# Last block's pieces in a place of their own in the score ring, and the first of two expert groups between a step's scores and its product with V

## The chip, the cores and the metric

One Trainium2 chip with eight cores. Each core runs the same program on one batch element (4096 tokens of 1024 features). The metric is the device time in microseconds of the slowest core. Times of the parts come from one profiled execution, which has the span of every core.

## The reference

```python
x = L0_attn_x                                   # (8, 4096, 1024) f32
xn = layernorm(x)
# attention, one head as wide as the model
Q = xn @ Wq.T + bq ; K = xn @ Wk.T + bk ; V = xn @ Wv.T + bv
attn = softmax(Q @ K.T / sqrt(1024))
# experts: each token goes to the one of 8 with the largest score
chosen = argmax(xn @ gate_w.T)
out = x + attn @ V + (xn + xn @ expert_w[chosen].T)
```

## The kernel before

**The stages.** A first stage (to about 320 us) computes the normalised x, its transpose KT (bf16, kept in SBUF), V and the transformed queries, and stores V and the queries in DRAM. The second stage is attention, over 16 blocks of 256 queries. A block has 16 pairs of key tiles (2 x 128 keys), so there are G = 256 score groups. From 161 steps on, the expert product runs beside attention.

**TensorE's order** is written out in the last loop of the program, over steps `gi`. A step issues: `scores(gi)`, 16 matmuls of 128x256 into the PSUM bank pS0 or pS1; at certain steps a small thing (`lsum`, the row sums of a block; `rowmax_t` and `shift_t`, transposes for the row maximum and for the shift); `pv(gi - 20)`, the product of the probabilities of 20 steps ago with V, eight matmuls of 128x512 into pA and pB; and `groups_at(gi)`, the expert groups of this step. Steps 256 and later have no scores.

**The expert groups.** The tokens are sorted by expert into NCT = 39 tiles of 128 rows. Tile ct has three groups, n = 3 ct + k. With k = 0 the gathered rows xg are transposed into pL (8 small matmuls); ScalarE empties pL to xgT. With k = 1 and k = 2 xgT is multiplied with half of the expert's weights wx (8 matmuls of 128x512 into pL); ScalarE empties pL to a half of ys. There is one bank pL for all groups, so each waits until ScalarE has emptied the one before. `group_step(n) = 161 + (9 n) // 10`: 117 groups in 105 steps, with two groups in each of the twelve steps 161, 170, 179, 188, 197, 206, 215, 224, 233, 242, 251 and 260. Their first groups are 0, 10, 20, ..., 110; those of 161, 188, 215 and 242 have k = 0.

**ScalarE's order** is written by half steps (dd = gi // 2) and isn't changed. In the iteration dd it does: at dd % 8 == 2 `o_evict`, which empties pA and pB of a finished block to o_sb (it waits for the block's last `pv`); then `g_evict` for the groups of step 2 dd - 1; `copy(2 dd)` of the scores to the ring; an exponential; `g_evict` for the groups of step 2 dd; `copy(2 dd + 1)`; an exponential. So for step 179, the emptying of its groups stands behind `o_evict`, which waits for `pv(159)` of the same step, and for step 260 that of group 109 (step 259) stands behind it too.

**POOL's queue** issues for each tile, in order: at times `o_add` of a block (it waits for the scatters in flight to land, then adds o_sb to the output in DRAM), the gather of rows of tile ct + 2, the two gathers of weights of ct + 2 (each once the half of tile ct is multiplied), and the scatter of ys, which adds to the output in DRAM, and which waits for the last `o_add` to land (`b_st`). The first half of a tile is emptied only when the scatter two tiles back has landed.

**The end.** `final_last` on VectorE takes the last block's four quarters straight from PSUM as `pv` delivers them (`pe_z`), scales them, adds the bias, and writes them to o_sb; POOL adds each to the output as it comes. o_sb is still the source of the transfer of the block before, so VectorE waits for that first (`b_st >= 32 * s`).

**The ring** holds the scores in 20 slots of 2 KB per partition, from 152 KB on; group g uses slot g % 20. Slots 0 to 3 are last used by groups 240 to 243.

Of the kernel before, what the change touches and what calls it, by code (L numbers as in the profile page):

```python
# [7 lines left out]
F32 = mybir.dt.float32  # L8
# [6 lines left out]
D = 1024  # L15
# [18 lines left out]
def build_nc(S=4096):  # L34
# [4 lines left out]
    G = HP * NQS  # L39
# [32 lines left out]
    with contextlib.ExitStack() as _es:  # L72
# [3 lines left out]
        def sem(name):  # L76
            return _es.enter_context(nc.semaphore(name))

        def at(name, shape, dt, kb):
            return nc.alloc_sbuf_tensor_at(name, shape, dt, offset=int(kb * KB) - 64)  # L80
# [48 lines left out]
        o_sb = at("o_sb", [128, 2 * D], F32, 136)  # L129
        bvb = at("bvb", [128, D], F32, 144)  # L130
        ring = at("ring", [128, NRING * 512], F32, 152)
        gx = [at("gx0", [128, D], F32, 192), at("gx1", [128, D], F32, 196),
              at("gx2", [128, D], F32, 200), at("gx3", [128, D], F32, 148)]
        qb1 = at("qb1", [128, NDC * 256], BF16, 204)
# [38 lines left out]
        b_st = sem("b_st")  # L173
# [16 lines left out]
        ac_e = sem("ac_e")  # L190
# [39 lines left out]
        with contextlib.ExitStack() as _ps:  # L230
# [7 lines left out]
            pO = [pA, pB]  # L238
# [18 lines left out]
            def kp(g):  # L257

                s, h = divmod(g, HP)
                return h if s % 2 == 0 else HP - 1 - h  # L260
# [13 lines left out]
            def group_step(n):  # L274
                return EST + (n * 9) // 10

            def groups_at(st):
                return [n for n in range(NGR) if group_step(n) == st]
# [97 lines left out]
            def _(g):  # L376
# [72 lines left out]
                def o_add(s, n_y):  # L449

                    for p in range(2):
                        if n_y > p:
                            g.wait_ge(st_y[p], 16 * ((n_y - p + 1) // 2))
                    if s == NQS - 1:
                        for k in range(4):
                            q, h = divmod(k, 2)
                            i = 2 * s + q
                            g.wait_ge(dv_y, 2 * s + k + 1)
                            g.wait_ge(st_t[i % 4], 16 * (i // 4 + 1))
                            g.dma_start(out_h[i * 128:(i + 1) * 128, h * 512:(h + 1) * 512],  # L460
                                        o_sb[:, k * 512:(k + 1) * 512],
                                        accum_op=Alu.add).then_inc(b_st, 16)
                        return
                    g.wait_ge(dv_y, 2 * s + 2)
                    for q in range(2):
                        i = 2 * s + q
                        g.wait_ge(st_t[i % 4], 16 * (i // 4 + 1))
                        g.dma_start(out_h[i * 128:(i + 1) * 128, :],
                                    o_sb[:, q * D:(q + 1) * D],
                                    accum_op=Alu.add).then_inc(b_st, 16)  # L470
# [36 lines left out]
                for i in range(NT):  # L507
# [7 lines left out]
                    if i % 3 < 2 and n_w < NPC:  # L515
                        w_cast(n_w)
                        n_w += 1
                o_add(n_o, 0)
                n_o += 1
                g.wait_ge(dv_sl, 1)  # L520
# [29 lines left out]
            def _(v):  # L550
# [137 lines left out]
                def final_last():  # L688

                    s = NQS - 1  # L690
                    v.wait_ge(pe_l, s + 1)
                    v.reciprocal(linv[:], pM[:, 448:450])
                    v.wait_ge(b_st, 32 * s)
                    v.drain()
                    for k in range(4):
                        q, h = divmod(k, 2)
                        v.wait_ge(pe_z, k + 1)
                        v.scalar_tensor_tensor(
                            o_sb[:, k * 512:(k + 1) * 512], pO[q][:, h * 512:(h + 1) * 512],
                            linv[:, q:q + 1], bvb[:, h * 512:(h + 1) * 512],  # L700
                            op0=Alu.mult, op1=Alu.add).then_inc(dv_y, 1)

# [343 lines left out]
            def _(t_):  # L1046
# [32 lines left out]
                def qproj(w, dt):  # L1079
                    k = 8 * w + dt  # L1080
                    if k >= 2:
                        t_.wait_ge(ac_q, k - 1)
                    for dc in range(NDC):
                        mm = t_.matmul(q_bank(w, dt),  # L1084
                                       m_sb[:, dc * D + dt * 128:dc * D + (dt + 1) * 128],
                                       KT_v[:, dc, w * 512:(w + 1) * 512],
                                       start=(dc == 0), stop=(dc == NDC - 1))
                    mm.then_inc(pe_q, 1)
# [62 lines left out]
                def scores(gi):  # L1151
                    s = gi // HP
                    if gi % HP == 0:
                        t_.wait_ge(ld_q[s % 2], 16 * (s // 2 + 1))
                    if gi >= 2:
                        t_.wait_ge(ac_c, gi - 1)
                    else:
                        t_.wait_ge(ac_q, 8 * NW - 8)
                        t_.wait_ge(ac_t, NT)
                    for kk in range(2):  # L1160
                        k = 2 * kp(gi) + kk
                        for dc in range(NDC):
                            mm = t_.matmul(pS[gi % 2][:, kk * 256:(kk + 1) * 256],  # L1163
                                           KT_v[:, dc, k * 128:(k + 1) * 128],
                                           qb[s % 2][:, dc * 256:(dc + 1) * 256],
                                           start=(dc == 0), stop=(dc == NDC - 1))
                    mm.then_inc(pe_s, 1)
# [95 lines left out]
                for gi in range(G + LAG + 4):  # L1263
                    if gi < G:
                        scores(gi)
                    if gi < NDC:
                        if gi == 0:
                            t_.wait_ge(ac_v, NT)
                        qproj(NW - 1, gi)
                    if HP - NT // 4 <= gi < HP:  # L1270
                        cterm(gi - HP + NT // 4)
                    if gi >= 39 and (gi - 39) % HP == 0 and gi < G + 16:
                        lsum((gi - 39) // HP)
                    if gi == G - 1 + LAG:
                        lsum(NQS - 1)
                    if 0 <= gi - LAG < G:
                        pv(gi - LAG)
                    if gi >= HP and gi % HP == 0 and gi // HP <= NQS:
                        rowmax_t(gi // HP - 1)
                    if gi >= HP and gi % HP == 1 and gi // HP <= NQS:  # L1280
                        shift_t(gi // HP - 1)
                    if gi == 4 * NT + 1:
                        count()
                    if 140 <= gi < 156 and gi % 2 == 0:
                        for t in range(4):
                            invert(2 * (gi - 140) + t)
                    for n in groups_at(gi):
                        group(n)

    return nc  # L1290
# [63 lines left out]
```

## Time and profile before

| | us |
|---|---|
| median of 3 runs | 1419.08 |
| the runs | 1418.25 to 1419.78 |
| the profiled execution | 1419.29 |
| its span, core 3, the slowest | 1417.7 |
| spans of the cores | 1404.9 to 1417.7 |
| TensorE busy (core 3) | 1342.9, 95% |
| VectorE, ScalarE, POOL busy | 66%, 44%, 22% |

The span runs from the first to the last instruction of a core. The profile's times are those of core 3 if nothing else is said. Busy TensorE time rests on modelled ends of the matmuls: the recorded end of the last of a group lies somewhat behind the point at which the next may start. In a timeline, one line is one or several like instructions: start in us, length in us, engine, line of the kernel, operation, result and operands, count, and in brackets how long the engine had been idle and what released it.

### The profile page before, as it was taken

Reading aid. Unit: us, or ns where it says so; the run is one execution under the profiler, and the core shown is the slowest. Engines: PE = TensorE matmul, PEld = TensorE weight load, DVE = VectorE, ACT = ScalarE, POOL = GpSimd, SP = SyncE. Lnnn points to the kernel's source line nnn. Section 1 sums busy time; section 2 is a strip of 40 time slices with the busy share of each in tenths; the row PEclk is TensorE's granted clock in tenths of the full one; section 3 lists DMA queues with packets and bytes.
Section 4 is the critical chain, followed back from the end, with each engine's and each line's share of the span. In section 5 each row is a group of like instructions: output and inputs, shape, how many; then the busy total and the mean of one; then the engine's idle time right before and its main releaser. Section 6 shows DMA issues by size and latency. Waiting matters only on the chain.

```text
span 1417.7 us, 25764 instructions; the slowest of 8 cores (1404.9 to 1417.7 us)
## 1 busy us (share of the span) xinstructions
PE 1342.9 (95%) x9042; PEld 827.6 (58%) x9042; DVE 937.2 (66%) x1325; ACT 617.8 (44%) x903; POOL 311.6 (22%) x352
## 2 busy tenths in 40 slices
PE   4879999999999999999999999999999999999995
PEld 1434444458666666666666666666666666666642
DVE  0489998826889999999998984343434443434363
ACT  0656666533444444444443334344443434444341
POOL 5011110001101111010110103333333333343331
PEclk9989999999999999999999999999999999999998
DMA  9959996527977668686683525696978778778657
GB/s 153 268 143 225 235 232 209 171 75 169 250 215 210 187 167 233 168 218 185 161 212 112 172 77 147 164 240 143 256 191 189 198 173 247 213 178 223 157 116 152
DMA packets 80013, 263.57 MB, mean 186 GB/s; under 512 B 16015, under 2 KB 16271, under 8 KB 75792
## 3 DMA queue, kind: packets, MB, share of 16 engines
q0 software_dynamic: 47616, 154.72, 48.2%
q1 hardware_dynamic: 32272, 107.20, 24.8%
q8 instruction: 76, 1.25, 0.4%
q14 instruction: 49, 0.40, 0.1%
HBM read 255.83 MB, written 95.94 MB: 248 GB/s over the span
## 4 chain that ended last, share of the span: by engine, by line
PE 81%; DMA 5%; DVE 4%; DVEq 3%; ACT 3%; issue 2%; POOL 1%; another core or an unknown queue 0%; ACTq 0%; POOLq 0%; SPq 0%
PE pS L1163 27%; PE pB L1193 13%; PE pA L1193 12%; PE pL L1258 9%; PE pS L1084 7%; PE pA L1066 4%; PE pB L1066 3%; DMA vr<-s_V 2%; DMA wk_b<-wk 2%; DVEq L622 2%; DVE junk L571 1%; PE pL L1247 1%; DMA out<-ys,perm_u 1%; PE pS L1074 1%; DVE lacc L626 1%
## 5 line engine op out<-in xcount | busy, mean ns | idle before, releaser
L1163 PE MATMUL pS<-qb,KT 128*128 128x256 bf16 x4096 | 489.0, 273 | 1.0 <-ACT qt_sb L941 1.0
L1163 PEld LDWEIGHTS pS<-qb,KT 128*128 128x128 bf16 x4096 | 397.8, 98 | 87.2 <-issue 2.0
L995 ACT ACTIVATE ring<-pS 128x512 f32<-128x512 f32 x256 | 152.9, 597 | 423.8 <-PE pS L1163 400.9
L1193 PE MATMUL pA<-vr,pr 128*128 128x512 bf16 x1020 | 303.7, 379 | 3.3 <-DMA vr<-s_V 2.8
L1193 PE MATMUL pB<-vr,pr 128*128 128x512 bf16 x1020 | 304.2, 380 | 2.4 <-ACT o_sb L1012 2.2
L643 DVE TENSOR_TENSOR em<-em,ring 128x1024 f32<-128x1024 f32 x96 | 117.7, 1226 | 245.9 <-ACT ring L995 221.6
L1004 ACT ACTIVATE pr<-ring,consts 128x512 bf16<-128x512 f32 x256 | 182.1, 714 | 1.4 <-DVE ring L615 1.4
L571 DVE SCALAR_TENSOR_TENSOR junk<-gx,mv,gwb 128x1024 bf16<-128x1024 f32 x128 | 159.4, 1283 | 32.5 <-ACT ring L995 24.7
L1193 PEld LDWEIGHTS pB<-vr,pr 128*128 128x128 bf16 x1020 | 99.2, 98 | 125.2 <-issue 7.1
L571 DVE SCALAR_TENSOR_TENSOR junk<-xr,mv,gwb 128x1024 bf16<-128x1024 f32 x128 | 159.4, 1282 | 5.8
L615 DVE TENSOR_TENSOR ring<-ring,shift 128x1024 f32<-128x1024 f32 x128 | 156.1, 1219 | 1.2
L1258 PE MATMUL pL<-wx,xgT 128*128 128x512 bf16 x624 | 147.4, 379 | 8.9 <-ACT xgT L1018 5.4
L626 DVE TENSOR_TENSOR lacc<-lacc,pr 128x1024 f32<-128x1024 f32 x112 | 137.4, 1227 | 21.4 <-ACT pr L1004 10.7
L1193 PEld LDWEIGHTS pA<-vr,pr 128*128 128x128 bf16 x1020 | 99.2, 99 | 74.3 <-issue 6.3
L487 POOL DMA_INDIRECT wx<-s_w,wi x78 | 83.2, 1067 | 243.8 <-PE pL L1258 99.2
L1023 ACT ACTIVATE ys<-pL 128x512 f32<-128x512 f32 x78 | 46.6, 598 | 155.6 <-PE pL L1258 155.6
L1258 PEld LDWEIGHTS pL<-wx,xgT 128*128 128x128 bf16 x624 | 60.1, 98 | 81.3 <-issue 11.4
L446 POOL DMA_DIRECT2D out<-gx x32 | 17.3, 540 | 401.6 <-ACT gx L983 392.8
L1084 PE MATMUL pS<-KT,m_sb 128*128 128x512 bf16 x448 | 101.3, 379 | 0.0
L497 POOL DMA_INDIRECT out<-ys,perm_u x39 | 66.8, 1713 | 53.2 <-DMA out<-o_sb 26.0
L1084 PEld LDWEIGHTS pS<-KT,m_sb 128*128 128x128 bf16 x448 | 43.8, 98 | 52.9
L1066 PE MATMUL pA<-wv_b,KT 128*128 128x512 bf16 x256 | 61.4, 395 | 0.8 <-ACT m_sb L933 0.5
(153 smaller groups left out, 1008.5 us busy)
## 6 DMA issues: line engine op xcount, KB each, us to landing
vr<-s_V SPq DMA_DIRECT2D x135, 512.0 KB, 29.4
s_w<-ewl POOLq DMA_DIRECT2D x32, 512.0 KB, 12.3
gx<-x POOLq DMA_DIRECT2D x32, 512.0 KB, 6.3
out<-gx POOLq DMA_DIRECT2D x32, 512.0 KB, 4.7
out<-o_sb POOLq DMA_DIRECT2D x30, 512.0 KB
xr<-x POOLq DMA_DIRECT2D x28, 512.0 KB, 14.6
s_xnb<-xnb SPq DMA_DIRECT2D x32, 256.0 KB, 10.2
s_V<-vt SPq DMA_DIRECT2D x16, 512.0 KB, 11.9
```

The lines of the kernel that those rows point to most:

```text
L487: g.indirect_dma_start(wx[ct % 2][h][:], None, s_w, bass.IndirectOffsetOnAxis(wi[:, 2 * ct + h:2 * ct + h + 1], 0), bounds_check=last, oob ...
L571: return v.scalar_tensor_tensor(junk[k % 2][:], src, mv[:, 2 * i:2 * i + 1], gwb[:, (e % 4) * D:(e % 4 + 1) * D], op0=Alu.subtract, op1=Al ...
L615: v.tensor_tensor(o, o, shift[:].rearrange("p (a q) -> p a q", a=1) .to_broadcast([128, 4, 256]), op=Alu.subtract).then_inc(dv_h, 1)
L626: v.tensor_tensor(lacc[:], lacc[:], p, op=Alu.add).then_inc(dv_a, 1)
L643: v.tensor_tensor(em[:], em[:], ring_d(d), op=Alu.max)
L995: s_.activation(ring_p(gi), pS[gi % 2][:], Act.Copy).then_inc(ac_c, 1)
L1004: s_.activation(pr_p(j), ring_p(j), Act.Exp, bias=cc(C_ZERO), scale=1.0 / 32.0).then_inc(ac_e, 1)
L1066: mm = t_.matmul(pO[i % 2][:, h * 512:(h + 1) * 512], KT_v[:, dc, i * 128:(i + 1) * 128], wv_b[:, dc * D + h * 512:dc * D + (h + 1) * 512] ...
L1084: mm = t_.matmul(q_bank(w, dt), m_sb[:, dc * D + dt * 128:dc * D + (dt + 1) * 128], KT_v[:, dc, w * 512:(w + 1) * 512], start=(dc == 0), s ...
L1163: mm = t_.matmul(pS[gi % 2][:, kk * 256:(kk + 1) * 256], KT_v[:, dc, k * 128:(k + 1) * 128], qb[s % 2][:, dc * 256:(dc + 1) * 256], start= ...
L1193: mm = t_.matmul(pO[q][:, h * 512:(h + 1) * 512], p[:, kk * 256 + q * 128:kk * 256 + (q + 1) * 128], vr[v_place[j]][:, o:o + 512], start=( ...
L1258: mm = t_.matmul(pL[:], xgT[:, dc * 128:(dc + 1) * 128], wx[ct % 2][h][:, dc * 512:(dc + 1) * 512], start=(dc == 0), stop=(dc == NDC - 1))
```

## The change

`final_last` writes to a new tile `o_last`, which lies on slots 0 to 3 of the ring, and POOL sends from it. Its wait for the transfer of the block before becomes a wait for the exponential of group 243. In TensorE's loop, a step with two groups issues the first directly behind the scores, ahead of everything else of the step.

```diff
+        o_last = at("o_last", [128, 2 * D], F32, 152)
...
                             g.dma_start(out_h[i * 128:(i + 1) * 128, h * 512:(h + 1) * 512],
-                                        o_sb[:, k * 512:(k + 1) * 512],
+                                        o_last[:, k * 512:(k + 1) * 512],
                                         accum_op=Alu.add).then_inc(b_st, 16)
...
                     v.reciprocal(linv[:], pM[:, 448:450])
-                    v.wait_ge(b_st, 32 * s)
+
+                    v.wait_ge(ac_e, G - 12)
                     v.drain()
                     for k in range(4):
                         q, h = divmod(k, 2)
                         v.wait_ge(pe_z, k + 1)
                         v.scalar_tensor_tensor(
-                            o_sb[:, k * 512:(k + 1) * 512], pO[q][:, h * 512:(h + 1) * 512],
+                            o_last[:, k * 512:(k + 1) * 512], pO[q][:, h * 512:(h + 1) * 512],
...
                 for gi in range(G + LAG + 4):
                     if gi < G:
                         scores(gi)
+                    step_groups = groups_at(gi)
+                    if len(step_groups) == 2:
+                        group(step_groups[0])
+                        step_groups = step_groups[1:]
...
-                    for n in groups_at(gi):
+                    for n in step_groups:
                         group(n)
```

## Rows read from the trace of the kernel before

**Rows 1.** The list of cores: span, mean granted clock.
```profile
core 3: 1417.7 us, clock 0.989
...
core 6: 1416.5 us, clock 0.989
```

**Rows 2.** Waits, 860 to 1420 us: total us, times, longest us.
```profile
PE pL L1258 <- ACT xgT L1018: 5.4, 4, 1.4
...
PE pL L1258 <- ACT ys L1023: 3.6, 4, 0.9
PE pL L1247 <- ACT ys L1023: 3.5, 4, 1.0
```

**Rows 3.** Timeline of step 170, without the loads of weights.
```profile
910.51 1.91 PE L1163 MATMUL pS<-qb,KT 128*128 128x256 bf16 x16
...
910.77 1.02 ACT L1018 ACTIVATE xgT<-pL 128x1024 bf16<-128x1024 bf16 x1 [0.91 <-PE pL L1247]
...
912.25 0.59 PE L1193 MATMUL pA<-vr,pr 128*128 128x512 bf16 x2
...
913.98 1.89 PE L1258 MATMUL pL<-wx,xgT 128*128 128x512 bf16 x8
916.02 0.60 ACT L1023 ACTIVATE ys<-pL 128x512 f32<-128x512 f32 x1 [2.25 <-PE pL L1258]
...
916.76 1.89 PE L1258 MATMUL pL<-wx,xgT 128*128 128x512 bf16 x8 [0.89 <-ACT ys L1023]
```

**Rows 4.** Step 161: timeline of core 3; core 7's; core 3's windows (DMA share).
```profile
865.20 1.91 PE L1163 MATMUL pS<-qb,KT 128*128 128x256 bf16 x16
...
867.76 0.71 ACT L1004 ACTIVATE pr<-ring,consts 128x512 bf16<-128x512 f32 x1
...
868.79 0.61 PE L1247 MATMUL pL<-identb,xg 128*128 128x128 bf16 x8
...
870.66 1.89 PE L1258 MATMUL pL<-wx,xgT 128*128 128x512 bf16 x8 [1.26 <-ACT xgT L1018]
...
864.75 0.61 PE L1247 MATMUL pL<-identb,xg 128*128 128x128 bf16 x8 [0.41 <-DMA xg<-s_xnb,perm_u]
...
867.00:867.50 0.50, 0.50 (x5) 0.24 (x3) 0.00 (x0) 0.24 (x1) 0.00 (x0) 1.00 0.39 139
```

**Rows 5.** Timeline of step 179, then of step 260.
```profile
956.47 1.91 PE L1163 MATMUL pS<-qb,KT 128*128 128x256 bf16 x16
...
960.26 1.02 ACT L1011 ACTIVATE o_sb<-pA 128x1024 f32<-128x1024 f32 x1 [0.52 <-PE pB L1193]
...
962.08 0.61 ACT L1023 ACTIVATE ys<-pL 128x512 f32<-128x512 f32 x1
...
962.83 0.61 PE L1247 MATMUL pL<-identb,xg 128*128 128x128 bf16 x8 [1.00 <-ACT ys L1023]
...
1362.11 0.61 ACT L1023 ACTIVATE ys<-pL 128x512 f32<-128x512 f32 x1
...
1366.39 0.61 PE L1247 MATMUL pL<-identb,xg 128*128 128x128 bf16 x8 [0.84 <-ACT ys L1023]
```

**Rows 6.** Timeline of the end.
```profile
1399.09 1.02 PE L1181 MATMUL pA<-vr,pr 128*128 128x512 bf16 x4
...
1405.12 1.41 DVE L698 SCALAR_TENSOR_TENSOR o_sb<-pA,linv,bvb 128x512 f32<-128x512 f32 x2 [5.62 <-DMA out<-o_sb]
...
1406.63 3.46 POOL L460 DMA_DIRECT2D out<-o_sb  x4 [8.69 <-DVE o_sb L698]
```

**Rows 7.** Windows of the end: busy us by engine, granted clock, DMA share, GB/s.
```profile
1398.00:1404.50 6.50, 2.97 (x17) 1.43 (x14) 0.17 (x1) 0.00 (x0) 0.00 (x0) 1.00 0.90 151
...
1404.00:1404.50 0.50, 0.00 (x0) 0.00 (x0) 0.00 (x0) 0.00 (x0) 0.00 (x0) 1.00 0.10 16
...
1408.00:1408.50 0.50, 0.00 (x0) 0.00 (x0) 0.00 (x0) 0.00 (x0) 0.50 (x2) 0.50 1.51 82
```

**Rows 8.** ScalarE's timeline of core 4.
```profile
1021.18 0.60 ACT L1023 ACTIVATE ys<-pL 128x512 f32<-128x512 f32 x1 [3.52 <-DMA out<-ys,perm_u]
```

## The prediction

> **What bounds the kernel now.** I read first the list of the cores. Core 3 is the slowest, 1.2 us ahead of core 6 [rows 1], so the sum is made on core 3 and the others are only watched. Then the list of waits, for TensorE, from 860 us on, where the expert groups run beside attention. It names three kinds of wait in this stretch, twelve in number, and all twelve are the second group of a pair waiting for ScalarE to empty the one bank pL: 5.4 us (4 times, for xgT), 3.6 us (4 times) and 3.5 us (4 times) (for ys) [rows 2]. No DMA stands among them. So in this half TensorE sets the pace, and what it saves shortens the span, until the last groups are done. Last, the timeline of the end: VectorE is ready for the last block's pieces at 1399.5 us (5.62 before 1405.12), yet starts at 1405.12, when the block before has landed in DRAM; the pieces are then sent from 1406.63 on, and the span ends at 1417.7 [rows 6].
>
> **The change on TensorE, from a plain pair.** Two groups fall together in steps 161, 170, 179, ... 260: twelve steps, nine apart. Step 170 shows the pieces [rows 3]: scores 910.51 to 912.25 (1.74 us), product with V 912.25 to 913.98 (1.73), group 10 from 913.98. A group of this kind is eight matmuls of the same form as the product's, so its successor could start at 915.71. It starts at 916.76: 1.05 us lost. The row says 0.89 idle; the other 0.16 is that a recorded matmul end lies 0.16 us behind the point where the next could start (the scores' record ends at 912.42, the product starts at 912.25). So each wait in the list costs 0.16 more than it says.
>
> After the change group 10 follows the scores. It needs the xgT of the group before: emptied from 910.77 for 1.02 us, so ready at 911.79 plus some 0.15, and wanted at 912.25: no wait, with 0.3 to spare. Group 11 then comes 1.73 us after group 10 has ended (the product lies between), and emptying takes 0.16 + 0.60 + 0.14: no wait, if ScalarE is free. Gain 1.05.
>
> **Where ScalarE isn't free.** Its program isn't changed, and this decides three cases.
>
> - The four pairs whose first group is the transposition (steps 161, 188, 215, 242). ScalarE does the copy of the scores and one exponential before it empties anything. In step 161 the scores start at 865.20 and the exponential at 867.76, that is S+2.56 [rows 4]. ScalarE's back-to-back pieces start 0.10 before the recorded end of the last (o_sb at 960.26, 1.02 long, second half and ys following at 0.91 each [rows 5]), so xgT starts at S+3.17 and is there at S+4.19, usable at S+4.34 to S+4.45. TensorE has done scores (1.74), transposition (0.61 - 0.16 = 0.45) and product (1.73) at S+3.92. A wait of about 0.5 us remains, of 1.37 + 0.16 = 1.53 now. Gain 1.0 each (step 215 has the row sums' small matmuls between, which may cover part of the rest).
> - Step 179. ScalarE empties the finished attention block (two halves) ahead of this pair's first group, and the block is finished only by this step's product with V. Now that costs little, as the product comes first: o_sb from 960.26, ys at 962.08, group 21 at 962.83, which is S+6.36 with S = 956.47 [rows 5]. After the change the product runs from S+3.46 to S+5.19, o_sb starts at S+5.19 + 0.16 + 0.16 = S+5.5, ys 1.82 later at S+7.33, done at S+7.93, and group 21 at S+8.1. This step gets 1.7 us longer.
> - Step 260 has no scores any more, so the moved group comes straight behind group 109. Its bank is emptied behind the block too, from 1362.11 to about 1362.7 [rows 5]; group 110 starts at 1362.85, product at 1364.58, group 111 at 1366.31, against 1366.39 now. Gain 0.1.
>
> Step 161 has one thing more. Its first group waits for the first gather of rows. In core 3 that group starts at 868.79 without a wait; in core 7 it waited 0.41 us for the gather, with the same order of work. Moved, it is wanted at 866.95. On core 3 the DMA engines are still working until about 867.4 (share 0.39 in 867.0 to 867.5) [rows 4], so I take 867.4 for the landing; the bounds are 866.95 and 868.79. From there 0.45 + 1.73 + 0.11 (the shift's two transposes) gives group 1 at 869.7, against 870.66: gain 0.9, between -0.4 and 1.1 (the last is where xgT is late by the exponential). Core 7 loses some 0.5 here, but has 2.3 us in hand.
>
> The sum: steps 170, 197, 224, 251: 4 x 1.06 (3.6 / 4 + 0.16) = 4.2. Steps 206, 233: 2 x 1.0 ((3.5 - 1.0) / 3 + 0.16; the 1.0 is step 179's) = 2.0. Steps 188, 215, 242: 3.0. Step 161: 0.9. Step 260: 0.1. Step 179: -1.7. Together 8.5 us.
>
> Nothing is issued in a moved step beyond matmuls. The gathers that POOL sends on a group's end go out earlier against the step, never later; the V loads that SP sends on a product's end go 0.7 us later against the scores, with no wait for vr in this stretch to start from [rows 2]. The transposes for the row maximum and for the shift come up to 1.7 us later in steps 224, 161 and 233; VectorE holds its queue for them, but their subtraction is first used two steps on.
>
> **The end.** The pieces now go to slots 0 to 3 of the ring, and the wait for exponentials that comes in is long past. VectorE can start when the first quarter of the last product is there: 1399.09 plus two matmuls, 1399.7 [rows 6]. It starts 5.4 us earlier, and so can POOL (1.51 us behind VectorE, now 1406.63, then 1401.2), which has sent the block before by 1398.0 (it is idle from there on [rows 7]). But the transfers meet on the same engines. The block before moves data until about 1404.1 (share 0.90 over the 6.5 us before 1404.5, but 0.10 in their last half), and the pieces move theirs from about 1408.0 (share 1.51 from there) [rows 7]. Between is a hole of 3.9 us. The sends of both are 1 MB at a DMA share near 1, so if the new pieces queue behind the old block, the hole closes and no more: gain 3.9. Bounds: 0 if the pieces, twice as many descriptors in flight, drain correspondingly slower; 5.4 if they share the engines without slowing. I take 3.9, as the engines are full on both sides of the hole.
>
> The Trainium skill (DMA: Bandwidth & Descriptors, section Anatomy of one DMA) puts a DMA at about 2.0 us fixed plus its bytes at 436 GB/s, so some 4.4 us for this 1 MB. By that the old block would be down near 1402 and the pieces would end as early as VectorE lets them: the 5.4 us above. The trace doesn't agree: its row has 151 GB/s over 6.5 us, so the row's number stands.
>
> **Sum.** 8.5 + 3.9 = 12.4 us. The profiled execution took 1419.3 us with a span of 1417.7 on core 3, that is 1.6 around it, which stays. It gives 1406.9; the median of the runs is 0.2 lower than the profiled one: 1406.7. Core 6 (1416.5) with the same terms stays below core 3.
>
> **Rivals.**
>
> - All stalls go, ScalarE's order costs nothing (steps 179 and 260 gain 1.0 each, no rest of 0.5): 5.4 + 3.6 + 3.5 + 12 x 0.16 = 14.4, with 3.9 it is 18.3: 1400.8. For it: eleven of twelve pairs have nothing odd about them. Against: the o_sb rows ahead of ys. Chance 0.04.
> - The end gains nothing, since the two blocks' transfers only share the engines: 8.5 alone, 1410.6. For it: share near 1 on both sides. Against: the hole itself is idle time. Chance 0.09.
> - Moved groups find their gathered rows or weights late, as in step 161, in the pairs behind an o_add, where POOL had been blocked: six such pairs would pay up to 2.0 of their 1.7 + 0.3 us head start, half of them on average 1.0, so 6 us less: 1412.7. For it: core 7's 0.41. Against: no other wait for a gather in any pair. Chance 0.09.
> - The other side, slower. Before an expert tile's first half can be emptied, the scatter two tiles back must have landed, and that one waits at POOL for the block's sum to land, seven times in this stretch. On core 4 ScalarE already waited 3.52 us there, until 1021.18 [rows 8]. Its usual wait for the group itself is 2.25 [rows 3], so it came 1.3 late; TensorE wants the bank scores and product later, 3.47 less 0.16 + 0.60 + 0.14 for the emptying, 2.6, so 1.3 us were left. A faster TensorE brings the wait nearer while the chain of transfers stays as long: it decides from 1.3 us more on. If each of the seven took 4 us more, 7 x 2.7 = 19 us come back, 7 more than the 12.4 saved: 1426. Against: between such a scatter and its use lies one pair, 1.0 us; core 3 has no such wait at all. Chance of slower 0.04.
>
> **How the numbers follow.** Forecast 1406.7, chance 0.70; its own range, from the bounds of step 161, of the rests and of the end, is 1404.5 to 1409.5. The remaining 0.04 is change without effect, by a cause not named here. About 0.2%, 2.8 us, is what can be told from nothing here. The first three rivals are all faster than 1416: faster 0.92, same 0.04, slower 0.04. The range that holds 8 in 10 reaches to the two rivals above the forecast, in part: 1403.2 to 1411.5.
>
> **What would show it.** In the waits of TensorE: the 12 become about 5: step 161 on a gather, 188 and 242 (215 perhaps) about 0.5 for xgT, 179 about 2.8 for ys, 260 about 1.0 ahead of its first group. Nothing for vr or wx. In the timeline of step 179, o_sb between the product and ys. At the end, VectorE's first piece 0.7 us behind the start of the last product, POOL's sends right behind, and a DMA share without a hole between the blocks. I am wrong if the hole stays, if step 179 gets no longer, or if new waits for DMAs stand in the list.

## The result, and the profile after

The changed kernel took 1413.62 us (median of 19 runs) beside 1421.06 us for the kernel before. Some executions of both kernels fell into a slower state, in which a die runs at a lower clock, and the ratio is taken from the others alone: it is 0.9939, with a 95% interval of 0.9917 to 0.9961. On the 1419.08 us of before that is 8.7 us faster, between 5.5 and 11.8, so near 1410.4 us where 1406.7 was forecast. The forecast gain of 12.4 us (ratio 0.9913) lies just outside the interval. The direction was right and the size too large.

The list of cores comes first (span, mean granted clock), against [rows 1]:

```profile
core 0: 1404.2 us, clock 0.991
core 1: 1418.5 us, clock 0.988
core 2: 1401.2 us, clock 0.991
core 3: 1394.6 us, clock 0.992
core 4: 1397.6 us, clock 0.991
core 5: 1402.3 us, clock 0.989
core 6: 1402.8 us, clock 0.989
core 7: 1406.8 us, clock 0.987
```

This execution took 1420.07 us, because of core 1. Core 3, on which the sum was made, went from 1417.7 to 1394.6, though its new program saves it only some 13 us: the rest lies ahead of step 161, where both kernels do the same and every core's start differs by some us from run to run. So two executions of one core can't be subtracted. What can be compared is the length of a step. Below, a step is the time from its first score matmul to the next step's. Before the change this length is the same on all eight cores to 0.01 us in nearly all steps, so the differences are easy to read.

TensorE's waits on core 3 from 850 us on (us in total, times, longest), against [rows 2]:

```profile
PE pL L1249 <- ACT ys L1025: 2.7, 1, 2.7
PE pL L1260 <- ACT ys L1025: 1.0, 1, 1.0
PE pL L1249 <- DMA xg<-s_xnb,perm_u: 1.0, 1, 1.0
PE pL L1260 <- ACT xgT L1020: 0.9, 3, 0.3
```

Six waits stand here in place of twelve: step 179 (2.7), step 260 (1.0), step 161 on its gather (1.0), and what is left of the pairs with a transposition. Step 170 on core 3, against [rows 3] (start, length, engine, line, operation, count, idle time before):

```profile
900.22 1.91 PE L1165 MATMUL pS<-qb,KT 128*128 128x256 bf16 x16
...
901.96 1.89 PE L1260 MATMUL pL<-wx,xgT 128*128 128x512 bf16 x8
...
903.69 0.59 PE L1195 MATMUL pA<-vr,pr 128*128 128x512 bf16 x2
...
905.42 1.89 PE L1260 MATMUL pL<-wx,xgT 128*128 128x512 bf16 x8
907.14 1.91 PE L1165 MATMUL pS<-qb,KT 128*128 128x256 bf16 x16
```

Scores, group, product, group, and no idle time: four times 1.73, as worked out ahead. But core 7 shows something else in step 161, where core 3 waited 1.0 us:

```profile
860.55 1.91 PE L1165 MATMUL pS<-qb,KT 128*128 128x256 bf16 x16
866.22 1.01 PE L1249 MATMUL pL<-identb,xg 128*128 128x128 bf16 x8 [3.77 <-DMA xg<-s_xnb,perm_u]
867.03 1.06 PE L1195 MATMUL pA<-vr,pr 128*128 128x512 bf16 x2
867.88 1.06 PE L1195 MATMUL pB<-vr,pr 128*128 128x512 bf16 x2
...
871.84 1.91 PE L1165 MATMUL pS<-qb,KT 128*128 128x256 bf16 x16
```

It waits 3.77 us for the rows, and then its matmuls are slow: the transposes take 1.01 us where they take 0.61 elsewhere, and pairs of product matmuls start 0.85 us apart, not 0.43. The windows of core 7 (us, busy us by engine, granted clock, DMA share, GB/s) say why:

```profile
860.00:862.00 2.00, 2.00 (x19) 1.61 (x18) 1.83 (x4) 0.23 (x1) 0.00 (x0) 1.00 0.99 250
...
866.30:869.30 3.00, 3.00 (x14) 1.60 (x14) 0.00 (x0) 1.02 (x1) 0.99 (x1) 0.50 0.00 0
```

The granted clock is 1.00 (2.4 GHz) ahead of the wait and 0.50 (1.2 GHz) behind it. The step takes 11.29 us instead of the 6.05 that it takes where the rows are in time.

The end on core 3, timeline and windows, against [rows 6] and [rows 7]:

```profile
1381.12 1.02 PE L1183 MATMUL pA<-vr,pr 128*128 128x512 bf16 x4
...
1381.82 1.41 DVE L700 SCALAR_TENSOR_TENSOR o_last<-pA,linv,bvb 128x512 f32<-128x512 f32 x2 [0.28 <-PE pA L1183]
...
1383.34 3.46 POOL L461 DMA_DIRECT2D out<-o_last  x4 [4.21 <-DVE o_last L700]
...
1378.00:1384.50 6.50, 5.01 (x26) 2.35 (x24) 2.85 (x5) 0.00 (x0) 2.29 (x4) 1.00 0.94 122
...
1385.00:1387.00 2.00, 0.00 (x0) 0.00 (x0) 0.00 (x0) 0.00 (x0) 1.80 (x3) 0.57 1.36 184
```

VectorE starts 0.70 us behind the last product, POOL 1.52 behind VectorE, and the hole in the DMA share is gone. From the start of the last product to the end of the span core 3 takes 13.5 us, where it took 18.6: 5.1 less. On the mean of the cores it is 13.4 against 18.4, so 4.9.

**All cores and all traces in one table.** It is worked out from the traces, step by step, and is used for every experiment below. "161" and "179+180" are the lengths of those steps. "Rest" is the sum of the other 91 steps from 162 to 254: first as the quiet cores have it (per step the lower quartile of the eight), then what the cores have above that, mean and largest. The last two columns are the sum of all 94 steps. All are us.

```
                     161   179+180  rest:   above it     steps 161-254
                    mean    mean    quiet  mean  most    mean   worst
before              7.26   12.00    460.6  0.0    0.0    479.9  480.4
after               7.56   14.10    451.0  3.0   13.0    475.6  485.5
e0_after_again      6.80   14.40    451.0  1.3    3.9    473.5  478.9
e1_end_only         7.58   12.00    460.6  0.1    1.0    480.3  481.4
e2_groups_only      7.43   14.14    450.9  1.0    2.5    473.5  475.2
e3_nine_pairs       7.67   12.01    450.9  1.1    3.8    471.7  473.9
e4_empty_first      7.07   11.39    450.9  0.5    2.0    469.9  474.1
e5_rows_early       6.05   15.31    450.9  0.8    3.0    473.1  475.2
e6_both             6.05   10.85    451.2  1.4    2.8    469.5  470.9
e6_both_again       6.22   10.98    450.9  1.1    3.4    469.3  472.2
e7_small_before     7.86   12.00    460.6  0.0    0.0    480.5  483.5
e8_small_after      8.00   14.80    450.9  1.1    5.1    474.8  479.0
e9_all_three        6.14   10.85    451.0  0.0    0.0    467.9  468.2
```

Before, the cores are alike (at most 480.4). After, they lie between 471.4 and 485.5. The nine ordinary pairs save the same on every quiet core: 460.6 - 451.0 = 9.6 us. What the change gives away is in the other three columns, and the experiments take these one by one. The table stops at step 254. From step 255 to the last product before takes 54.1 to 54.3 us; with the groups moved, single cores take up to 57.9 (core 3 of e6) by further waits of up to 2.5 us and at times a lower clock, which the table leaves out.

### The profile page after: what moved, and what is told of

Same layout as the page of the kernel before. It is cut to its first block, busy times and chain, and to the rows that moved or that the text cites. A ratio compares the mean times of both kernels' runs of the same rounds, so it can differ in the third digit from the quotient of the medians.

```text
span 1418.5 us, 25764 instructions; the slowest of 8 cores (1394.6 to 1418.5 us)
## 1 busy us (share of the span) xinstructions
PE 1346.1 (95%) x9042; PEld 828.0 (58%) x9042; DVE 937.2 (66%) x1325; ACT 616.4 (43%) x903; POOL 313.6 (22%) x352
## 4 chain that ended last, share of the span: by engine, by line
PE 78%; DVE 5%; DMA 4%; ACT 4%; DVEq 3%; issue 3%; another core or an unknown queue 2%; POOL 1%; SPq 1%; ACTq 0%; POOLq 0%
PE pS L1165 25%; PE pB L1195 12%; PE pA L1195 12%; PE pL L1260 9%; PE pS L1086 7%; PE pA L1068 4%; PE pB L1068 3%; DMA vr<-s_V 2%; DVEq L623 2%; DMA wk_b<-wk 2%; DVE junk L572 1%; PE pL L1249 1%; DMA xg<-s_xnb,perm_u 1%; ACT pr L1006 1%
## 5 line engine op out<-in xcount | busy, mean ns | idle before, releaser
L1020 ACT ACTIVATE xgT<-pL 128x1024 bf16<-128x1024 bf16 x39 | 39.9, 1023 | 52.3 <-PE pL L1249 34.0
```

## The experiments

Theory A, formed on the trace of after: the sizes for a quiet core hold, and the missing time is three waits that most cores don't show, or not in full. They are rows that come late in step 161; the long wait of step 179 with the slower clock behind it; and a chain of scatter, block sum and scatter that holds up ScalarE (steps 192, 206, 224). Its rivals: the end gained less than it seems, or the two parts of the change disturb each other; or the profile of after was simply an odd one.

**The two parts, each alone.** e1_end_only is the kernel before with `o_last` and its wait, e2_groups_only has the moved groups and the old end.

```diff
 e1_end_only, against after
-                    if len(step_groups) == 2:
-                        group(step_groups[0])
-                        step_groups = step_groups[1:]
 e2_groups_only, against after
-                    v.wait_ge(ac_e, G - 12)
+                    v.wait_ge(b_st, 32 * s)
...
-                            o_last[:, k * 512:(k + 1) * 512], pO[q]...
+                            o_sb[:, k * 512:(k + 1) * 512], pO[q]...
```

> The end alone: the last pieces in the ring, the groups in their old order. Theory A (the terms of the sum hold on a core that nothing disturbs; what is missing comes from late transfers and a halved TensorE clock on single cores, of which the slowest core collects the worst): from the start of the last product to the span's end 13.5 us in place of 18.4 (mean of the cores before), so 4.9 us less, and as this touches nothing earlier the whole follows: 1416.2 against 1421.1, ratio 0.9966. Theory B (the end gains less than its trace says, since another core or the final wait decides): under 2 us, ratio above 0.9985. Steps 161 to the last product stay at 533.9 us on every core.

> The moved groups alone, the end as before. Theory A: quiet cores take 525.5 us from step 161's scores to the last product, in place of 533.9 (8.4 less), but on two to four cores late gathers (step 161, up to 4 us; step 206), the scatter awaited in step 191 and the clock behind the wait of step 179 give 1 to 10 us back, so that the slowest core gains only 4 to 5 us: ratio 0.9965 to 0.9972. Theory C (the spread of the slowest core is the same for both kernels and the prediction missed by chance): 8.4 us of gain, ratio 0.994.

Measured, beside 1422.81 for before: the end alone 1415.31, ratio 0.9957 (0.9936 to 0.9978), 6.1 us; the groups alone 1416.14, ratio 0.9969 (0.9946 to 0.9993), 4.4 us. From the start of the last product to the end e1 takes 13.0 to 13.7 us, e2 15.6 to 17.6. The new end is 13.4 on the mean of the cores in e1 as in after. The old one isn't the same in each trace: 18.4 in before, 17.9 in e7 (below) and 17.1 in e2. So by its own piece the end gives 3.7 to 4.9 us, near its forecast of 3.9 or somewhat above; the rest of the 6.1 is within the interval. The groups give little more than half of their 8.5, and Theory C's ratio of 0.994 lies just outside the interval of e2. The two add up to 10.5, near the 8.6 of both together, within the intervals: no sign that they disturb each other. What is missing, is missing in the groups.

**Without the doubtful pairs.** e3_nine_pairs keeps the old order in steps 161, 179 and 260. e4_empty_first moves the pairs of 161 and 179 too, but ScalarE empties group 20 ahead of the finished block in step 179 (and step 260 keeps the old order).

```diff
 e3_nine_pairs
-                    if len(step_groups) == 2:
+                    if len(step_groups) == 2 and gi not in (161, 179, 260):
 e4_empty_first
+                    odd_groups = groups_at(2 * dd - 1)
                     if dd % 8 == 2 and dd >= 18 and (dd - 18) // 8 < NQS - 1:
+                        if len(odd_groups) == 2:
+                            g_evict(odd_groups[0])
+                            odd_groups = odd_groups[1:]
                         o_evict((dd - 18) // 8)
...
-                    if len(step_groups) == 2:
+                    if len(step_groups) == 2 and gi < G:
```

> As changed, but steps 161, 179 and 260 keep the old order. Theory A: step 179 is 1.7 us shorter again, step 161 at 5.5 us on every core with no wait for the first gather above 0.5 us, no wait over 1.5 us in TensorE and so no halved clock: quiet cores 525.5 - 1.7 + 0.3 = 524.1 us, and the slowest core is 2.5 to 4 us faster than the changed kernel, near 1409.5 where it has 1413: ratio to before 0.990 to 0.992. Theory C: 1.5 us faster than the changed kernel, no more.

> As changed, but ScalarE empties the first group of step 179 ahead of the finished block, and step 260 keeps the old order. Theory A: step 179 comes to 6.9 us from 8.1 + 0.45, so 2.7 us less: quiet cores 522.8 us from step 161 to the last product; the late first gather stays. The whole 3 to 4 us under the changed kernel (2.7, and the clock where it fell), ratio 0.990 to 0.992. If ScalarE's order isn't the cause of the long step 179, nothing changes there: 8.6 us as before.

Measured: e3 1407.52, ratio 0.9892 (0.9849 to 0.9934), 15.4 us below before; e4 1407.6, ratio 0.9894 (0.9858 to 0.993). Both lie below the 0.9939 of the full change, though their intervals still overlap with its own (from 0.9917) by a little; what each does is read from the steps. e3 leaves step 179 at 12.0 us for 14.1; e4 brings it to 10.85 on six cores (core 7 is told of below). The timeline of e4's step 179 on core 3, against [rows 5]:

```profile
951.43 1.91 PE L1169 MATMUL pS<-qb,KT 128*128 128x256 bf16 x16
...
953.18 1.89 PE L1264 MATMUL pL<-wx,xgT 128*128 128x512 bf16 x8
...
955.16 0.60 ACT L1025 ACTIVATE ys<-pL 128x512 f32<-128x512 f32 x1 [0.47 <-PE pL L1264]
...
956.63 0.61 PE L1253 MATMUL pL<-identb,xg 128*128 128x128 bf16 x8
956.95 1.02 ACT L1013 ACTIVATE o_sb<-pA 128x1024 f32<-128x1024 f32 x1 [1.19 <-PE pB L1199]
957.08 1.91 PE L1169 MATMUL pS<-qb,KT 128*128 128x256 bf16 x16
```

ys is emptied at 955.16, ahead of o_sb, and group 21 follows the product without a wait. So step 179's loss was ScalarE's order alone, as the prediction had it. But step 161 stays late in both (7.67 and 7.07 on the mean, 9.79 and 10.22 on the worst core). The 5.5 us that had been expected for step 161 in e3 was too low at once, as a quiet core takes 7.18 there in the old order. And the rows come up late in e3 with the old order too: the gather can be later than either order wants it.

**The rows of step 161.** e5_rows_early sends the first two gathers of rows ahead of the last gather of weights and the block's sum. e6_both is e4 and e5 together.

```diff
+                for p in range(4):
+                    g.wait_ge(st_t[p], 16 * (NT // 4))
+                g.wait_ge(dv_p, 1)
+                x_gather(0)
+                x_gather(1)
                 g.wait_ge(pe_p, 8 * HP + NV1)
                 w_gather(1, 1)
                 o_add(n_o, 0)
                 n_o += 1
```

> As changed, but POOL sends the first two gathers of rows ahead of the last gather of weights and of the block's sum (they wait for the same table as before, which is there at 851.5 us, and the weights' gather only starts at 852.1). If step 161's extra time (0.1 to 4.7 us over the quiet cores, 1.0 on average) is the late landing of the gather behind 2 MB of other transfers, then step 161 takes about 6.0 us on every core, no wait for xg is left there, and the sum of extra time over steps 161 to 254 falls by 1 us on average and by up to 4 on the worst core; the whole gains 1 to 2 us on the changed kernel. Rival: the gather is late because POOL's own issue is late; then nothing changes.

> As changed, with ScalarE's order at step 179 mended, step 260 in the old order, and the first gathers of rows sent early. Quiet cores: 471.2 - 2.9 - 0.1 = 468.1 us for steps 161 to 254; step 161 near 6.0 us everywhere. The whole 1 us better than the kernel with ScalarE's order alone: ratio to before near 0.988.

Measured, with 1427.19 for before on this chip: e5 1417.85, ratio 0.9938 (0.9914 to 0.9962); e6 1411.69, ratio 0.9884 (0.9858 to 0.991), the fastest of all, 16.5 us below before. Step 161 takes 6.05 us on all eight cores of both: the full gain of 1.13, so the late rows were the cause there. Not POOL's issue but the landing was late: in the old place the first gather goes out 9.9 us ahead of step 161's scores on every core, whether its rows then come late or not, and where the traces have the landing of the first two, it lies 10.5 to 15.4 us after the sending. In e5 and e6 the first goes out only 3.0 us earlier, ahead of the 2 MB, and the landings lie 3.7 to 7.9 us after the sending. And yet e5 as a whole gained nothing over the change. The table says where it went: its step 179+180 takes 15.31 us, the longest of all. On core 0 of e5:

```profile
967.74 0.61 PE L1249 MATMUL pL<-identb,xg 128*128 128x128 bf16 x8 [2.73 <-ACT ys L1025]
968.18 3.25 PE L1165 MATMUL pS<-qb,KT 128*128 128x256 bf16 x16
971.23 0.97 PE L1195 MATMUL pA<-vr,pr 128*128 128x512 bf16 x2
972.03 0.60 PE L1195 MATMUL pB<-vr,pr 128*128 128x512 bf16 x2
```

The same wait of 2.73 us, and the scores behind it take 3.25 us for 1.91. It is the clock again. In the trace of after, cores 3 and 6 have this same wait (core 3's lines first):

```profile
953.22 0.61 PE L1249 MATMUL pL<-identb,xg 128*128 128x128 bf16 x8 [2.73 <-ACT ys L1025]
953.66 1.91 PE L1165 MATMUL pS<-qb,KT 128*128 128x256 bf16 x16
...
957.53 1.01 PE L1249 MATMUL pL<-identb,xg 128*128 128x128 bf16 x8 [2.73 <-ACT ys L1025]
958.34 2.86 PE L1165 MATMUL pS<-qb,KT 128*128 128x256 bf16 x16
...
957.60:960.50 2.90, 2.90 (x20) 2.28 (x21) 0.00 (x0) 1.02 (x1) 2.00 (x2) 0.54 0.19 20
```

One keeps the clock, the other's falls to a granted 0.54. Steps 179+180 take 13.73 us in the first case (but 14.53 and 14.97 on two cores of e0, which had another wait just ahead); in the second 15.0 to 15.4 on all cores but one (16.33 in e8, with another wait ahead too). The second case holds on 2 of 8 cores in after, 2 in e2, 2 in e0_after_again, 5 in e8 and all 8 in e5: 19 of 40, by the granted clock of each core behind the wait. A wait of 2.7 us thus costs 1.3 to 1.7 more, or nothing more, and what decides can't be read from these rows. The chip may have a part in it: 13 of the 19 are among the 16 cores of e5 and e8, which ran on one chip, and 6 among the other 24. So e5's missing gain may come from its chip as much as from its order of work. Nor is the length of the wait enough: the clock stayed behind these two longer ones (e2, core 4, step 161; e3, core 0, step 224), as the usual 0.61 and 1.89 us of the matmuls show:

```profile
866.74 0.61 PE L1249 MATMUL pL<-identb,xg 128*128 128x128 bf16 x8 [3.27 <-DMA xg<-s_xnb,perm_u]
...
1181.32 1.89 PE L1260 MATMUL pL<-wx,xgT 128*128 128x512 bf16 x8 [3.60 <-ACT ys L1025]
```

In e6 and e9 the wait is gone, and step 179+180 takes 10.85 on all 16 cores (in a second trace of e6 11.2 and 11.6 on two). In e4 it is 10.85 on six; core 7 shows the chain of the next experiment there, with the slow clock behind it:

```profile
953.93 0.60 ACT L1025 ACTIVATE ys<-pL 128x512 f32<-128x512 f32 x1 [5.48 <-DMA out<-ys,perm_u]
...
954.67 3.37 PE L1264 MATMUL pL<-wx,xgT 128*128 128x512 bf16 x8 [2.38 <-ACT ys L1025]
```

**The chain.** e7 and e8 cut the sums of blocks 9 to 13 to 16 of their 1024 columns (the rest of these sums is left out), e7 on the kernel before, e8 on the change.

```diff
+                        wd = 16 if 9 <= s <= 13 else D
-                        g.dma_start(out_h[i * 128:(i + 1) * 128, :],
-                                    o_sb[:, q * D:(q + 1) * D],
+                        g.dma_start(out_h[i * 128:(i + 1) * 128, 0:wd],
+                                    o_sb[:, q * D:q * D + wd],
```

> The kernel before, but of the sums of blocks 9 to 13 only the first 16 of 1024 columns are added to the output (the semaphores stay): 5 MB of read-and-add less, and the scatters of the expert rows no longer wait for a 1 MB transfer. TensorE doesn't wait for these transfers before the change, so the time stays within 1 us: steps 161 to 254 at 479.8 us on every core, ratio 0.999 to 1.001.

> The changed kernel, with the sums of blocks 9 to 13 cut to 16 columns in the same way. If the extra time in steps 191, 192, 206, 207 and 224 (up to 4 us on a core) is TensorE, now ahead, meeting the chain scatter, block sum, scatter, it goes: extra time in these steps under 0.2 us on average (1.6 with the sums whole), ScalarE's waits for a scatter gone, and the whole is 2 to 4 us faster than the changed kernel, ratio 0.991. Step 161's wait for the gather gets shorter too, as block 9's sum stands ahead of it. If it is a general slowing of memory, the extra time stays where it was.

Measured: e7 1427.19, ratio 1.0004 (0.9982 to 1.0026); e8 1418.62, ratio 0.9947 (0.9926 to 0.9969), against 0.9939 of the change without the cut. So no gain came in the time. In the trace, what stood in steps 192, 206 and 224 is gone, but e8's steps 161 and 179+180 were worse than after's (8.00 for 7.56, 14.80 for 14.10) and its cores 2 and 3 had 3.2 and 5.1 us in other steps (164, 189, 215 and 240 above all). e7 had late rows in step 161 on four cores, by 3.7 us on one and 0.4 to 0.6 on three, in the old order of work (480.5 on the mean for 479.9). That left the chain half shown: right in its steps, unseen in the sum, and the 2 to 4 us that were expected of e8 did not come. Core 7 of after shows how it works, POOL first, then ScalarE and TensorE:

```profile
1001.88 1.86 POOL L469 DMA_DIRECT2D out<-o_sb  x2 [9.61 <-DMA out<-ys,perm_u]
...
1012.25 1.62 POOL L498 DMA_INDIRECT out<-ys,perm_u  x1 [4.59 <-DMA out<-o_sb]
1014.14 1.42 POOL L479 DMA_INDIRECT xg<-s_xnb,perm_u  x1 [0.27 <-issue]
...
1018.38 1.61 POOL L498 DMA_INDIRECT out<-ys,perm_u  x1 [0.27 <-PE pL L1249]
...
1027.31 0.60 ACT L1025 ACTIVATE ys<-pL 128x512 f32<-128x512 f32 x1 [5.96 <-DMA out<-ys,perm_u]
...
1028.05 1.89 PE L1260 MATMUL pL<-wx,xgT 128*128 128x512 bf16 x8 [1.02 <-ACT ys L1025]
...
1018.00:1027.00 9.00, 9.00 (x63) 5.65 (x60) 4.70 (x5) 2.23 (x3) 3.95 (x4) 1.00 1.01 250
```

POOL waits 9.61 us for the scatter in flight before it sends the block's sum, and 4.59 for the sum before it sends the next scatter. Then it sends at once what had piled up, at a DMA share of 1.01, and the scatter of 1012.25 is what ScalarE waits for until 1027.31, 15 us on. TensorE feels 1.02 of it. In before ScalarE waited 2.29 us for this scatter on this core, hardly longer than its usual 2.25 for the group itself, and TensorE not at all. This core isn't ahead of before, though: by its loss in step 161 it is 3.1 us behind it here. Its scatter was sent 3.4 us later than in before (at 1008.82 there) and took 15.0 us to land, not 11.6. So here it is the longer landing that shows, and not only the head start of TensorE.

**The sum theory, as a whole.** To tell the three causes from chance, the change ran once more beside e6 and beside e9_all_three, which is e6 with the cut of e8 (the same part of the sums is left out).

> The changed kernel itself once more, beside the two mended ones on the same chip. If its missing gain is the sum of three things (late rows at step 161, the long wait of TensorE at step 179 with what it does to the clock behind it, and the chain scatter, block sum, scatter), the quiet cores show 471.2 us for steps 161 to 254 again, and the extra over it is some 3 to 4 us on the mean of the cores, 6 or more on the worst one, at steps 161, 179, 180, 192, 206 and 224. Ratio to the kernel before 0.9939, within 0.002. If the first profile was an odd one and the extra is chance, the mean extra falls to 1 or less and the ratio to 0.991 (the forecast).

> Rows early at step 161 and ScalarE emptying the moved group before the finished block at step 179. Sum theory: quiet cores 468.1 us for steps 161 to 254, extra on the mean 1.4 us, nearly all at steps 192 and 224 (the chain), a ratio of 0.988 to 0.990, so 5 to 8 us below the changed kernel on the same chip: 3.1 of it on all cores alike (468.1 against 471.2), 2 on the mean of the cores by less extra, and more on the slowest one. Rival, that these two places matter only by their sizes on a quiet core: 3.1 us, a ratio of 0.992.

> The kernel of the run before with the sums of blocks 9 to 13 cut to 16 of 1024 columns (those sums are left out), so that the chain scatter, block sum, scatter is short. Sum theory: nothing is left that stops TensorE beyond the quiet cores' 468.1 us: extra on the mean at most 0.4 us, none at steps 192, 206 and 224, each core within 1 us of 468.1, and a time 1 to 2.5 us below the run before (the worst core's 2.8 there goes). Rival, that the extra in steps 192 and 224 comes from something other than the block sums (a shared cause such as DMA contention between cores): extra stays near 1.4 and the time the same as the run before.

On this chip the granted clock was low ahead of step 161 (0.94 to 0.97 over most executions), so the times are longer as a whole and carry no interval: before 1482.93, the change 1469.44, e6 1470.29, e9 1464.34. They don't tell e6 from the change: the expected 5 to 8 us didn't show in them, and the 6 us between e6 and e9 is more than the chain can be. The steps from 162 to 254 are nearly free of this and are read from the traces; step 161 starts at the low clock on a few cores (up to 6.6 us for 6.05, without a wait for rows), and after step 254 the clock falls on cores 4 to 7 again. e0 has 473.5 us on the mean and 478.9 on the worst core, with extra at 161, 179, 180, 192 and 224, at 190 and 215 too, and nearly none at 206: the extra is no accident of the first trace, though that trace had more of it. e6 has 469.3 and 472.2. And e9 has 467.9 to 468.2 on all eight cores. Its whole list of TensorE's waits from 870 us on, core 7, and it is the same list on each core:

```profile
PE pL L1254 <- ACT ys L1026: 0.8, 1, 0.8
PE pL L1265 <- ACT xgT L1021: 0.7, 2, 0.3
```

No wait for a DMA, and none above 0.8 us. With the rows early, step 179 mended and the sums cut, nothing is left of the extra in this trace (a mean of 0.0 in the rest). Since e9 differs from e6 by the block sums alone, the 1.1 us (most 3.4) of e6's rest hang on them. They are not all the chain's: 2.0 of core 7's are a wait for gathered rows in step 206, whose gather stands behind a block sum in POOL's queue. Two things keep this short of proof that the three causes are all of it. Each kernel has one or two traces here, and e8, with the sums cut as well, kept 3.2 and 5.1 us on two cores. And the cut also takes 5 MB of traffic from every core, so contention between the cores would shrink by it too; that rival isn't excluded. It is only less likely, as in both traces with cut sums the steps 192, 206 and 224 are clean on all cores.

## Why the prediction was wrong

**What held.** The sum for a quiet core was 8.5 us for the groups. From the start of step 161 to that of the last product, before took 533.9 to 534.6 us on every core, and after 525.4 to 525.9 on cores 2 to 5: 8.0 to 8.5 less. That this meets the 8.5 is in part luck: step 161 gave 0.1 to 0.6 on these cores and not 0.9, and the unforeseen 0.4 of step 215 made up for part of it. By kind: steps 170, 197, 224, 251 gave 1.05 each (1.06 foretold), 206 and 233 1.00 (1.0), 188 and 242 1.02 (1.0), 215 1.38, as its row sums' matmuls cover the rest of the wait, step 260 at most 0.1 (0.1), and step 179 lost 1.73 where the clock stayed (1.7). The rest of a wait in 188 and 242 is 0.3 in the list and 0.16 unlisted, the 0.5 of the prediction.

**What failed, term by term**, on the mean of the cores of the profiled execution:

- *Step 161, "I take 867.4 for the landing", gain 0.9.* It became a loss of 0.3 (7.56 for 7.26), and one of 3.5 on core 7 (11.29 for 7.76). In later traces with this pair moved the step gave 0.5 (e0) and 0.2 (e4), and lost 0.2 (e2) and 0.7 (e8). Part of this is the old order's own: in it the step took 7.58 to 7.86 on the mean in e1, e3 and e7, with up to 10.92 on one core, so the 7.26 of before was a lucky trace to compare with. The landing was read from one core's DMA share. With the rows in time the step gives 1.13 (e5). The bound of -0.4 was wrong for the same reason: it stood on the start of core 3's group, 868.79, which had not waited, and so only said that the rows were there by then on this core. Core 7's wait of 0.41 [rows 4] was the sign, and it was dismissed with 2.3 us "in hand".
- *Step 179, 1.7 us longer.* With step 180 it is 2.1 on the mean (14.10 for 12.00), and 3.0 to 3.4 where the clock falls. The prediction priced the wait and not what a wait of 2.7 us can do to the clock behind it.
- *"Core 3 has no such wait at all."* This was said against the fourth rival, and against the third "no other wait for a gather in any pair". Both mechanisms appear in small. The block sums, by the chain and by the rows whose gather stands behind them, cost 1.1 to 1.4 us on the mean of the cores of e6, up to 3.4 on one. The chain takes back 1 to 4 us on single cores, not 19. Late rows hit step 161 most, and step 206 on single cores (1.13 and 1.10 in after, 2.04 in e6).
- *"The sum is made on core 3 and the others are only watched."* Before, the eight cores took the same time for these steps to 0.6 us, so any core would do. The waits of the change hit single cores, and the time is the slowest core's. In the runs of the first chip used for experiments, the slowest core was 6.2 us above the mean before, and 8.3 in e2 (8.1 in the change's own). The full set of steps gained 6.4 us on the mean in e2 and e0 (479.9 to 473.5), 4.3 in after, and less on the worst core.
- *The end, 3.9.* Right in kind, and too small against before: 4.9 on the mean, 5.1 on core 3 (against the old end of e2 it is 3.7, so this term is the least sure of the misses). The hole closed, but the new pieces also ran beside the tail of the old block, where the share had been 0.10 [rows 7] and is now 1.36. The measured 5.1 lies near the bound of 5.4, that is, near the case in which the two share the engines without slowing. The Trainium skill (DMA: Bandwidth & Descriptors, Anatomy of one DMA) puts one DMA at about 2.0 us plus its bytes at 436 GB/s, by which the estimate would have been these 5.4 us. That rate shows in no row here: the windows of the end have 122 and 184 GB/s.

Together, for the profiled execution: 12.4 foretold; 161 takes 1.2 off, 179 and 180 take 0.4 off, other waits 3.0 off, step 215 gives 0.4 and the end 1.0. That leaves 9.2 (the mean of the spans fell by 8.5; 0.5 more is lost behind step 254), beside 8.7 for the slowest core by the ratio.

**What stays open.** Core 1 of after had 13.0 us beyond the quiet cores in the rest, more than any other core of any trace. Its semaphores came 1 to 3 us late in several steps, as here in step 215, where the clock fell too:

```profile
1151.40 1.02 ACT L1020 ACTIVATE xgT<-pL 128x1024 bf16<-128x1024 bf16 x1 [2.69 <-remote]
1152.67 3.57 PE L1260 MATMUL pL<-wx,xgT 128*128 128x512 bf16 x8 [2.73 <-ACT xgT L1020]
...
1153.00:1156.00 3.00, 3.00 (x8) 1.03 (x7) 0.37 (x1) 0.00 (x0) 0.10 (x1) 0.50 0.83 236
```

ScalarE's waits above 1.6 us with "remote" as the releaser stand behind 850 us on some of the cores 0 to 3 in every trace but e9, one of them in before, at no cost to TensorE. Many lie in steps in which cores 4 to 7 name a scatter (192, 207 or 208, 241, 255), and may be the same. Those in steps 164, 170 and 215 of this core, and the like in e8, are not, and what makes them wasn't found: they are a fourth cause, left out of the three above. It also stays open which of two cores with the same wait of 2.7 us loses its clock.

## What to carry to other kernels

Where cores run the same program and their steps agree to 0.01 us, there is slack that hides each core's own transfers; a change that takes the slack makes them visible, first on one core, and the slowest core's time is what counts. So take a landing time from all cores, the latest first, and take a single core's short wait for a transfer (0.41 us here) as a sign that the moved step will pay for it, on more cores and in other executions. Look at more than one trace of the kernel before, too. And price a new wait of TensorE as long as those here (1.9 to 3.8 us) at up to 1.7 us more than its length, or order the emptying engine's work so that it doesn't arise: here that one change of order made a ratio of 0.9894 (e4), with the rows sent early 0.9884 (e6), beside the 0.9939 of the change.

## What the runs showed of the hardware

- After a wait of TensorE of 2.7 us, in a stretch where it is busy all the time otherwise, the granted clock fell from 1.00 to about 0.5 on some cores and not on others with the same wait (2 of 8 in after, 8 of 8 in e5), at 1.3 to 1.7 us each in 18 of 19 cases. The length of a wait alone doesn't tell. In step 161 the clock fell behind waits for rows of 1.94, 1.97, 2.13, 2.39, 2.62 and 3.77 us (and of 1.97 once more), but not behind 1.84, 1.86 and 3.27; elsewhere it fell behind 2.38 (e4, core 7) and 2.73 (after, core 1, step 215), but not behind 2.42 (e0) and 3.60 (e3). In the old order it fell where two waits of one step lie close together: 0.81 us for rows and 1.26 for ScalarE on core 3 of e3, 2.00 and 1.26 on core 6 of e7. In before the longest wait of these steps was 1.4 us [rows 2], with steps alike to 0.01 us on the cores: no fall.
- Two blocks added to DRAM one behind the other, 1 MB each, overlap: the second's pieces start at 1383.34 while the first is still moving, the DMA share goes to 1.36, and on core 3 the end moves by 5.1 of the 5.3 us by which VectorE starts earlier against the last product.
- A scatter sent at 1012.25 beside three gathers at a DMA share of 1.0 took 15.0 us to land; the quickest of the four around it took 6.0, and the same scatter in before 11.6.
